# A two-layer decoder on one core: earlier loads, a later mask load and an earlier key/value product in its context stage

**Profile.** The page is one execution under the profiler, slowest core; times in us unless marked ns, Lnnn a source line. Parts: engine busy times, 40 slices in busy tenths (PEclk is TensorE's granted clock), DMA queues, the critical chain, the costliest instruction groups (busy, mean ns, idle before and its releaser), DMA issues. The chain is left out here.

```text
span 2407.2 us, 30492 instructions
## 1 busy us (share of the span) xinstructions
PE 2234.7 (93%) x12206; PEld 772.8 (32%) x12206; DVE 954.3 (40%) x1489; ACT 1630.8 (68%) x1295; POOL 477.2 (20%) x254
## 2 busy tenths in 40 slices
PE   7899999899979988999899999999999977999898
PEld 3333333344446632222211111111111122222466
DVE  6767776235441156666211111110111116886111
ACT  4899989633332223555599999999999964666433
POOL 0577776200100033666300000000000000000000
PEclk8999999999989988999999999999999996999899
DMA  1000000135643002000100010010000000000010
GB/s 44 5 9 5 5 1 1 36 137 207 214 164 149 24 0 71 1 1 1 30 16 1 1 42 1 1 42 1 1 1 1 1 6 5 1 1 1 22 35 25
DMA packets 29134, 79.03 MB, mean 33 GB/s; under 512 B 3473, under 2 KB 18977, under 8 KB 26929
## 3 DMA queue, kind: packets, MB, share of 16 engines
q1 hardware_dynamic: 15032, 30.75, 4.2%
q0 software_dynamic: 4384, 29.56, 3.5%
q10 hardware_dynamic: 9592, 16.96, 1.9%
HBM read 71.71 MB, written 5.59 MB: 32 GB/s over the span
## 5 line engine op out<-in xcount | busy, mean ns | idle before, releaser
L1918 ACT ACTIVATE crat_E<-banks 128x1536 f32<-128x1536 f32 x536 | 741.5, 1461 | 22.0 <-PE banks L1809 6.6
L1834 PE MATMUL banks<-crat_E,crat_vst 128*32 128x512 f32 (+1 forms) x3264 | 436.3, 607 | 0.5 <-ACT crat_E L1918 0.4
L1809 PE MATMUL banks<-crat_Q,mid_arena 52*128 52x512 bf16 x1600 | 322.4, 385 | 19.6 <-ACT crat_E L1918 15.3
L1945 DVE COPY crat_vst<-all_crossV 128x96 f32<-128x96 f32 x136 | 34.3, 253 | 635.3 <-PE banks L1834 635.2
L579 POOL TENSOR_TENSOR dist_wsum<-dist_wsum,dist_D 128x1024 f32<-128x1024 f32 x88 | 209.2, 2377 | 7.8
L1538 ACT ACTIVATE rotat_E<-banks 128x1024 f32<-128x1024 f32 x128 | 124.0, 1021 | 116.0 <-PE banks L1422 111.2
L434 DVE TENSOR_SCALAR dist_D<-banks,dist_k 128x512 f32<-128x512 f32 x256 | 178.6, 747 | 57.8 <-PE banks L245 57.8
L1809 PEld LDWEIGHTS banks<-crat_Q,mid_arena 52*128 52x128 bf16 x1600 | 59.3, 93 | 435.3 <-ACT crat_E L1918 301.0
L1604 DVE TENSOR_REDUCE rotat_mx<-banks 128x1 f32<-128x512 f32 x256 | 163.4, 686 | 69.9 <-PE banks L1393 68.7
L1538 ACT ACTIVATE lastat_E<-banks 128x1024 f32<-128x1024 f32 x128 | 123.9, 1020 | 85.6 <-PE banks L1414 85.6
L1604 DVE TENSOR_REDUCE lastat_mx<-banks 128x1 f32<-128x512 f32 x256 | 163.3, 686 | 36.9 <-PE banks L1393 35.1
(11 more groups left out here) (271 smaller groups left out, 2813.5 us busy)
## 6 DMA issues: line engine op xcount, KB each, us to landing
mlp_M<-in_mask POOLq DMA_DIRECT2D x28, 800.5 KB
mid_arena<-cross_k SPq DMA_DIRECT2D x42, 204.0 KB
moe_W<-in_experts SPq DMA_DIRECT2D x16, 512.0 KB, 3.6
mid_arena<-in_rot_tables ACTq DMA_DIRECT2D x8, 1024.0 KB, 19.6
mlp_C<-in_ctx SPq DMA_DIRECT2D x17, 384.0 KB, 4.6
cross_k<-mlp_kp ACTq DMA_DIRECT2D x17, 288.0 KB, 2.3
mlp_row<-in_mask POOLq DMA_DIRECT2D x1, 3202.0 KB, 12.7
mlp_M<-in_mask POOLq DMA_DIRECT2D x1, 3202.0 KB
```

The costliest lines, as they stand in the source:

```text
L1809: last = pe.matmul(PS[:, 3 * (at % 2) + k, :], K[s:s + ROWS, 2 * (g % 2) + pair, c * P:(c + 1) * P], Q[s:s + ROWS, 2 * g + pair, qh * HALF ...
L1834: last = pe.matmul(PS[32 * j:32 * j + 32, 6 + ps % 2, :], vst[keys, (ps * STEPS + c // 3) % 3, c % 3, j, :], E[keys, at // 3 % NE, at % 3, ...
L1918: act.activation(flat(E[:, at % NE, :, :]), flat(PS[:, 3 * (at % 2):3 * (at % 2) + 3, :]), ACT.Exp, scale=CROSS_SCALE).then_inc(s_e, 1)
```

**Timings so far.**

| What | Value |
|---|---|
| runs, us | 2405.54, 2414.19, 2414.41 (median 2414.19) |
| profiled execution, us | 2408.9 |
| its span, us | 2407.2 |
| mean granted clock of PE | 0.961 |
| PE busy | 2234.7 us, 93% |
| ACT busy | 1630.8 us, 68% |
| DVE busy | 954.3 us, 40% |
| POOL busy | 477.2 us, 20% |
| context stage, first product to the next norm's first instruction | 478.48 to 701.03 us |

**Task.**

```python
x = _layernorm(x + _L0_attn_ref(x, ...))                    # "ln1" in the kernel
x = _layernorm(x + _L0_xattn_ref(x, ctx_1024, ctx_1024))    # the context stage, then "ln2"
# with
h = einsum('eth,efh->etf', x, w1)        # 1024 x 6404, w1 = the context
a = gelu(h)                              # tanh form
return einsum('etf,efh->eth', a, w2)     # w2 = the same context
```

**Modification.**

- A class `ContextTiles` owns C, W and the semaphores of their loads. It is made ahead of the norm "ln1" and handed to it as `early`: SP issues pieces 0 and 1 and then W during that norm. Its scope closes behind the context stage, with a clearing block of its own.
- In the context stage SP begins with piece 2. Each load waits for `s_out` at 3i, as before.
- `keys_values` of a piece comes behind the `hidden` of its second chunk (k == 1), no longer its third.
- POOL waits for the first `hidden` before it loads `row`, and for `row` to land before it loads the first M.
- DVE's order becomes: rest 0, rest 1, hidden0, rest 2, the bias, look 0, rest 3, the sum (L850), rest 4, look 1, and then for i from 2 to 7: rest 2i + 1, look i, rest 2i + 2.

```diff
--- before.py
+++ after.py
@@ -692,25 +692,46 @@
                         act.activation(part(to, k), part(d, k), ACT.Identity, bias=shift).then_inc(s_out, 1)
-def context_mlp(nc, PS, x, w, Y, cross):
+class ContextTiles:
     RING = 3
+    def __init__(self, nc, ctx, w):
+        n = Names(nc, ctx, "context")
+        self.w = w
+        self.C = n.sb("C", [P, 2, self.RING, 2 * P])
+        self.W = n.sb("W", [P, 2 * P])
+        self.s_w, self.s_c = n.sem("w"), [n.sem("c0"), n.sem("c1")]
+    def load(self, sp, i, b):
+        sp.dma_start(self.C[:, b, :, :], self.w["ctx"][bass.ds(self.RING * i, self.RING)].rearrange("c p f -> p c f")
+                     ).then_inc(self.s_c[b], 16)
+    def early(self, sp):
+        for b in range(2):
+            self.load(sp, b, b)
+        sp.dma_start(self.W[:, :], self.w["cross_w"][:, 0:2 * P]).then_inc(self.s_w, 16)
+def context_mlp(nc, PS, x, w, Y, cross, tiles):
+    RING = tiles.RING
     STEPS = NC // RING
     W3 = RING * P
     assert NC % RING == 0 and STEPS == 2 * NT + 1 and Y == 6
     V, kmax, bad = cross["V"], cross["kmax"], cross["bad"]
     with ExitStack() as ctx:
         n = Names(nc, ctx, "mlp")
-        C = n.sb("C", [P, 2, RING, 2 * P])
+        C, W = tiles.C, tiles.W
         A = n.sb("A", [P, RING, T])
-        W = n.sb("W", [P, 2 * P])
         kp = n.sb("kp", [P, 2, 3, W3], BF16)
         R = n.sb("R", [P, 2, 2, W3])
         row = n.sb("row", [P, KEYS], I32)
@@ -721,7 +742,7 @@
         kbias = n.sb("kbias", [1, KPAD], BF16)
         s_row, s_bias, s_aux = n.sem("row"), n.sem("bias"), n.sem("aux")
         s_mask, s_looked, s_dve = n.sem("mask"), n.sem("looked"), n.sem("dve")
-        s_w, s_c = n.sem("w"), [n.sem("c0"), n.sem("c1")]
+        s_w, s_c = tiles.s_w, tiles.s_c
         s_h = n.sem("h")
         s_gelu = n.sem("gelu")
         s_out = n.sem("out")
@@ -743,13 +764,13 @@
             @block.sync
             def _(sp):
                 def load(i, b):
-                    sp.wait_ge(s_out, 3 * i if not isinstance(i, int) or i else 1)
-                    sp.dma_start(C[:, b, :, :], w["ctx"][bass.ds(RING * i, RING)].rearrange("c p f -> p c f")
-                                 ).then_inc(s_c[b], 16)
-                sp.dma_start(W[:, :], w["cross_w"][:, 0:2 * P]).then_inc(s_w, 16)
-                steps(sp, load)
+                    sp.wait_ge(s_out, 3 * i)
+                    tiles.load(sp, i, b)
+                load(2, 0)
+                with sp.Fori(1, NT) as i:
+                    load(2 * i + 1, 1)
+                    load(2 * i + 2, 0)
             @block.tensor
             def _(pe):
@@ -788,7 +809,7 @@
                     first = isinstance(i, int)
                     for k in range(RING):
                         hidden(i, b, k)
-                        if k == 2:
+                        if k == 1:
                             keys_values(i, b)
                         if k:
                             back(i, b, k - 1, start=first and k == 1)
@@ -800,7 +821,9 @@
             @block.gpsimd
             def _(pool):
+                pool.wait_ge(s_h, 1)
                 pool.dma_start(row[:, :], w["mask"][0].partition_broadcast(P)).then_inc(s_row, 16)
+                pool.wait_ge(s_row, 16)
                 pool.dma_start(M[:, :], w["mask"][0:P, :]).then_inc(s_mask, 16)
                 with pool.Fori(1, NT) as t:
@@ -847,8 +870,11 @@
                 dve.memset(kbias[:, KEYS:KPAD], PADDED).then_inc(s_bias, 1)
                 dve.tensor_scalar(kbias[:, 0:KEYS], hidden0[0:1, :], MASKED, None, ALU.mult).then_inc(s_bias, 1)
                 look(0)
+                rest(3, 1)
                 own.up(dve.tensor_reduce(bad[0:1, 1:2], hidden0[0:1, :], AX.X, ALU.add))
-                with dve.Fori(1, NT) as i:
+                rest(4, 0)
+                look(1)
+                with dve.Fori(2, NT) as i:
                     rest(2 * i + 1, 1)
                     look(i)
                     rest(2 * i + 2, 0)
@@ -2268,12 +2294,13 @@
         s_out = n.sem("stored")
         fixed = ((ident[:, :], "ident"), (center[:, :], "center"), (identb[:, :], "identb"), (cols[:, :], "cols"))
         distance_attention(nc, PS, x, a, 6, onesd, fixed)
-        layer_norm(nc, PS, "ln1", center, onesd, x, x, Y=6, bias=cols[:, 0:1])
         cross = {"V": n.sb("crossV", [P, NC, P]), "kmax": n.sb("crosskmax", [P, NC // 3 + 1]), "bad": n.sb("bad", [P, 4]),
                  "k": nc.dram_tensor("cross_k", (3, P, KPAD), BF16).ap(),
                  "kaux": nc.dram_tensor("cross_kaux", (4, KPAD), BF16).ap()}
-        context_mlp(nc, PS, x, a, 6, cross)
+        with ExitStack() as early:
+            context = ContextTiles(nc, early, a)
+            layer_norm(nc, PS, "ln1", center, onesd, x, x, Y=6, bias=cols[:, 0:1], early=context)
+            context_mlp(nc, PS, x, a, 6, cross, context)
         layer_norm(nc, PS, "ln2", center, onesd, x, x, Y=6)
         with ExitStack() as mid:
             m = Names(nc, mid, "mid")
```

**Outcome.** New time over old: 0.9945, so faster.

| | before | after |
|---|---|---|
| median of 10 runs each, us | 2408.76 | 2394.62 |
| lowest to highest, us | 2405.47 to 2414.41 | 2390.98 to 2404.15 |
| ratio of the times, 95% interval | | 0.9945 [0.9928, 0.9962] |
| profiled execution, us (span) | 2408.9 (2407.2) | 2404.15 (2402.5) |
| "ln1", first to last instruction on DVE, us | 6.66 | 8.21 |

The change won 9 to 17 us. The median is also the very number of the rival by which all is won (2394), so the time alone can't tell the two apart.

The account below looks back on a forecast made before the run. PE bounds the stage, so time is won only where it waits or runs at its lower clock. Removed 21.1 us less added 13.8 gives net 7.3: 2401.6 or 2406.9 by baseline, middle 2404 us, range 2390 to 2415.

Parts of the forecast that it names:

- the rival by which all is won: Step 7 doesn't wait, the mask quarters coming within 5 us of the look's end: gain 17.1 us, 2394; chance 0.16.
- start: Stage's start: pieces loaded during the norm let the first product come at about 474.7 instead of 478.48, 3.8 us won.
- clock of the first step: First step of the stage: a pause of only 1.2 us leaves PE at 2.4 GHz, 2.8 us won.
- wait for the second piece: Behind the first step: the stretch in which no engine works, PE waiting for C, goes; 5.1 us won.
- step at 533.4: Stretch 533.4 to 552.1: rest 3 between look and sum removes PE's wait for L828 and the lower clock; 7.1 us won.
- third piece: Near 496 us: the piece, issued behind M, lands with it and PE waits for C; 2.0 us lost (0 to 2.4).
- step 4: Step beginning at 533.4: look 0 frees the key bank after the earlier `keys_values` is due; 1.1 us lost (0 to 3.7).
- step 7: `keys_values` of piece 7 waits for L828, look 2 being held up by the one mask buffer; 9.8 us lost (8.5 to 11.5).
- later steps: Steps after the seventh: 0.7 us of room for L828 instead of 4.1 may make it late; 0.5 us lost (0 to 3).
- the clock rival: Each short wait of PE drops its clock, 2.6 us more each, first step slow again: gain 0.6 us, 2411; chance 0.12.
- the key bank would be late in every step: ACT's first part comes late, so `keys_values` waits in 15 steps; 19.5 us lost at 1.3 us each, about 2423; chance 0.05.
- the early start would not come: Norm's block holds SP, or the first product waits for something else: 6.6 us less won, 2410; chance 0.07.

Follow-up runs that it names:

- second profile: The changed kernel again, nothing edited, profiled and run once more: median 2395.45 us against 2406.14 before, ratio 0.9949, stage 218.12 us.
- one look a step: Two-mask-buffer kernel, mask quarters no longer waiting for PE's products, look t behind rest t + 2, bias and sum after the looks: median 2397.14 us, ratio 0.9952.
- paced: Two-buffer kernel with key product at third chunk; quarters three products earlier, look t behind rest 2t, bias and sum in own steps: median 2381.46 us, ratio 0.9882.

**Why the prediction was right, and where it was not.**

By its own steps, in us of the stage (forecast, measured in the first profile of after):

| step | forecast | measured | from |
|---|---|---|---|
| start | -3.8 | -3.5 | 4.58 to 1.08 behind the norm |
| clock of the first step | -2.8 | -2.7 | 12.70 to 9.97, clock 1.00 |
| wait for the second piece | -5.1 | -5.1 | gone |
| the step behind it | -2.3 | -2.3 | 13.9 to 11.62 |
| step at 533.4 | -7.1 | -7.1 | 18.7 to 11.62 |
| third piece | +2.0 | 0 | no wait in step 2 |
| step 4 | +1.1 | +0.9 | 12.52 less 11.62 |
| step 7 | +9.8 | +9.5 | 21.08 less 11.62 (9.8 in the second profile) |
| second clearing block | +0.4 | +0.4 | last store to norm, 3.67 to 4.04 |
| later steps | +0.5 | 0 | eight steps of 11.62 |
| net | -7.3 | -9.9 | |

**Right.** Step 7 was named with its cause and size: look 2 was forecast 14.6 us into step 6, or 15.3 with the 0.7 for piece 7, and came at 15.4 (564.92 - 549.55), released by the DMA of M. The wait was forecast at 7.2 and was 7.08; the clock's share at 2.6 and was 2.4 (9.46 - 7.08), at granted clock 0.51 behind the wait. Two mask buffers removed it.

**Mis-sized.** The third piece, 2.0 where it is 0. I had the row take 10.4 us and M issued at 487.1, ahead of piece 2 at 488.2, counted from a stage that starts at 474.7. In the trace the row is issued 2.3 us behind the first product's start (482.87 - 480.60), not 1.9, and takes 11.5 us to the issue of M (494.40 - 482.87). The two errors, 1.5 us together, turn the order round: piece 2 goes out 0.20 us ahead. With the order of the prediction, piece 2 takes 10.7 us, PE waits 2.62, and the step is 4.6 us longer, beyond the range I gave (0 to 2.4): the wait was about right, but my sum has no clock behind it (only the clock rival has), and the clock fell. That this second error did not show in after is luck: the wait did not come. The order of issue was the same in the second profile of after and with the key product moved back (0.19 and 0.22 us), so it is no accident of one run, though a narrow one.

The Trainium skill (DMA: Bandwidth & Descriptors, Queues, rings and completion order) has a DMA engine change between queues packet by packet; with M first the 10.7 us agree with it. Which case would come hung on a sum of durations that had to be closer than 0.2 us, and mine was off by 1.5.

**The level.** Of the 9.4 us between 2404 and 2394.62, 2.4 come from my taking the middle between the profiled execution (2401.6) and the median of three runs: the median of ten runs of before is 2408.76, that of the profiled execution. 2.6 are the terms above (9.9 - 7.3). The other 4.4 are not located; in the second group of runs the medians differ by 10.7 us, which leaves 1.6 or less beyond the stage. By the stage alone the ratio would be 0.9959 (9.9 of 2408.8), inside the interval, so they may be nothing but scatter: the ten runs of after go from 2391 at a mean granted clock of 0.967 to 2404 at 0.961, and in twelve profiles what lies behind the stage takes 1701.1 to 1706.8 us without a clear order by variant (1706.1 and 1706.8 in the two kernels without early loads, 1705.6 and 1701.1 in two profiles of after). I can't tell more from these runs. So that the time lies in the range is in part luck: the stage's gain and this scatter went the same way, and the lower end of the range, 2390, was set by the rival of the full gain, which did not come true.

**Rivals.** That all would be won fell with step 7, though the median, 2394.62, is that rival's number; only the trace tells the two apart. That each short wait lowers the clock fell for the waits that after has: the first step ran at 1.00 behind 1.45 us of idling, and step 4 at 1.00 with its wait of 0.64. For the wait in step 2, which after does not have, it was right: behind 2.62 us the clock fell to 0.50. That the key bank would be late in every step fell: eight steps of 11.62 behind step 7. That the early start would not come fell by the first product. Some small slips in the working change nothing: 23.2 - 16.8 is 6.4 and not 6.5, 15 x 0.5 is 7.5 and not 7.3, and the 1.5 us that the clock rival takes for a slow first step is in no row (the row's price is 2.8).

**What to carry to other kernels.**

Where one buffer is loaded, read and loaded again, work out the turn-round (here 12.1 to 12.8 us from the end of one look to the start of the next) before moving the reader closer to its predecessor: the engine behind the reader pays what is missing. A consumer that is moved earlier in its step uses up the slack of its producer, and it is worth that only if something waits for the consumer. Price a wait of PE together with the clock behind it: here one of 2.62 us made its step 4.6 longer, while seven of up to 1.73 left the clock at 1.00. Pace large transfers so that a small one on the critical path is issued ahead of them, and judge changes of a few us by the length of the stage in the profile when the rest of the program scatters by as much.

**What the runs showed of the hardware that was not expected.**

- 1.6 us in the order of issue of two transfers (piece 0.2 us ahead of M, or 1.4 behind, the latter in one run) moves the landing of the small one from 3.6 to 10.7 us.
- While masks load in every step, a piece takes 8.7 to 9.2 us to land (one look a step, product at the second chunk), against 3.3 to 3.5 behind the last mask. With the same bytes spread over twice the steps the medians are 4.2 (paced) and 4.5 (two buffers, product at the third chunk).
- Waits of PE of 0.64 to 1.73 us left its granted clock at 1.00 in all of nine cases (two in after, seven in the version with a look a step); waits of 2.58 to 3.07 us were followed by 0.50 to 0.57 in all of four, at some 2 us more each (4.6 less 2.62 for the first, 5.7 over the three others).
- Runs of one and the same kernel, the changed one, differ with PE's mean granted clock over the run: 2404.15 and 2403.66 us at 0.961 and 0.963, 2390.98 us at 0.967. That is 13 us, as much as the change is worth.
